# L1 attention: maxima rows issued by GpSimd, and the steps of a slot rearranged

## The diff under test

The DMA that brings the maxima into row 127 of `qD` moves from SyncE's queue to GpSimd's, behind GpSimd's two copies of a slot. The chain that projects sequence t+2 (turn of xn, projection, low half of the queries, copy of the turned queries) starts one step b earlier in each slot. The last steps of t-1 (last weighting, turn, normalising, gate) are each moved one or two steps later, to stand two steps apart, and the turn and normalising of the first half of t move from step 12 to 13.

```diff
--- before.py
+++ after.py
@@ -997,20 +997,10 @@
                     band = slice(ROWS * i, ROWS * i + USED)
                     sp.dma_start(qD[t % 2][band, f, i, :].bitcast(F32), qT[half][band, :, :].bitcast(F32)).then_inc(s[f"qD_loaded{half}"], 16)
 
-            def max_rows(t, half):
-
-                sp.wait_ge(s["mrow_ready"], 2 * t + half + 1)
-                f = slice(2 * half, 2 * half + 2)
-                sp.dma_start(qD[t % 2][LAST:P, f, :, :].rearrange("p g i q -> p (g i) q").bitcast(F32),
-                             mrow[half][:].bitcast(F32)).then_inc(s[f"max_loaded{half}"], 16)
-
             sp.wait_ge(s["rows_zeroed"], 3)
             for t in range(-2, n):
-                if t >= 0:
-                    max_rows(t, 1)
                 if 0 <= t + 1 < n:
                     bands(t + 1, 1)
-                    max_rows(t + 1, 0)
                 if t + 2 < n:
                     bands(t + 2, 0)
 
@@ -1023,6 +1013,14 @@
                 pool.memset(va[k][:, :, :, HD + 1:ROWS], 0.0)
                 pool.memset(va[k][:, :, :, HD:HD + 1], 1.0)
             pool.memset(qD[0][:].bitcast(F32), 0.0).then_inc(s["rows_zeroed"], 1)
+
+            def max_rows(t, par, half):
+
+                pool.wait_ge(s["mrow_ready"], 2 * t + half + 1)
+                pool.sem_inc(s["pturn"], 1)
+                f = slice(2 * half, 2 * half + 2)
+                pool.dma_start(qD[par][LAST:P, f, :, :].rearrange("p g i q -> p (g i) q").bitcast(F32),
+                               mrow[half][:].bitcast(F32)).then_inc(s[f"max_loaded{half}"], 16)
 
             def body(t, par, prev, cur, nxt, pre):
                 if nxt:
@@ -1035,6 +1033,10 @@
                     pool.wait_ge(s["xn_ready"], t + 3)
                     pool.sem_inc(s["pturn"], 1)
                     pool.tensor_copy(Y[:, bass.ds((t + 2) * R, R), 0:D], xn[:]).then_inc(s["y_formed"], 1)
+                if cur:
+                    max_rows(t, par, 1)
+                if nxt:
+                    max_rows(t + 1, 1 - par, 0)
 
             slots(pool, n, body, ahead=2)
 
@@ -1108,44 +1110,43 @@
                         scores(t, par, b)
                     if nxt:
                         form_max(t + 1, 1 - par, b)
-                    if b == 0:
+                    if b == 0 and nxt:
+                        pe.wait_ge(s["kT_ready"], 2 * (t + 1) + 1)
+                        pe.wait_ge(s["qT_ready"], 2 * (t + 1) + 1)
                         if prev:
-                            weigh(t - 1, 1 - par, NG - 1)
-                        if nxt:
-                            pe.wait_ge(s["kT_ready"], 2 * (t + 1) + 1)
-                            pe.wait_ge(s["qT_ready"], 2 * (t + 1) + 1)
-                            if prev:
-                                after(pe, s["y_written"], t - 1)
-                            turn_rows(1)
+                            after(pe, s["y_written"], t - 1)
+                        turn_rows(1)
+                    if b == 1 and prev:
+                        weigh(t - 1, 1 - par, NG - 1)
                     if b == 2 and cur:
                         after(pe, s["on_ready"], 2 * (t - 1) + 1 if prev else 0)
                         turn_max(t, 1)
-                    if b == 3 and prev:
-                        if cur:
-                            pe.wait_ge(s["mrow_ready"], 2 * t + 2)
-                        else:
-                            pe.wait_ge(s["on_ready"], 2 * (t - 1) + 1)
-                        turn_av(t - 1, 1)
-                    if b == 3 and pre:
+                    if b == 2 and pre:
                         pe.wait_ge(s["xn_ready"], t + 3)
                         if nxt:
                             pe.wait_ge(s["kT_ready"], 2 * (t + 1) + 2)
                         for r in range(R):
                             m = pe.transpose(pA[:, 0, r * P:(r + 1) * P], xn[:, r, :], K.ident[:])
                         m.then_inc(s["xn_turned"], 1)
-                    if b == 4 and prev:
-                        pe.wait_ge(s["on_ready"], 2 * t)
-                        for r in range(R):
-                            m = pe.transpose(pC[:, r * P:(r + 1) * P], on[:, r, :], K.ident[:])
-                        m.then_inc(s["on_turned"], 1)
-                    if b == 5 and pre:
+                    if b == 4 and pre:
                         pe.wait_ge(s["xT_ready"], t + 3)
                         if nxt:
                             pe.wait_ge(s["qT_ready"], 2 * (t + 1) + 2)
                         for r in range(R):
                             m = pe.matmul(pA[:, r, 0:WIDTH], xT[:, r * P:(r + 1) * P], wall[:], start=True, stop=True)
                         m.then_inc(s["proj_done"], 1)
+                    if b == 4 and prev:
+                        if cur:
+                            pe.wait_ge(s["mrow_ready"], 2 * t + 2)
+                        else:
+                            pe.wait_ge(s["on_ready"], 2 * (t - 1) + 1)
+                        turn_av(t - 1, 1)
                     if b == 6 and prev:
+                        pe.wait_ge(s["on_ready"], 2 * t)
+                        for r in range(R):
+                            m = pe.transpose(pC[:, r * P:(r + 1) * P], on[:, r, :], K.ident[:])
+                        m.then_inc(s["on_turned"], 1)
+                    if b == 8 and prev:
                         pe.wait_ge(s["onT_ready"], t)
                         pe.matmul(pC[:, 0:seq], wgate[:], onT[:], start=True, stop=True).then_inc(s["gate_done"], 1)
                     if b == 8 and pre:
@@ -1169,7 +1170,7 @@
                         for r in range(R):
                             m = pe.matmul(pA[:, 1, r * P:(r + 1) * P], og[:, r * P:(r + 1) * P], wo[:], start=True, stop=True)
                         m.then_inc(s["attn_done"], 1)
-                    if b == 12 and cur:
+                    if b == 13 and cur:
                         if nxt:
                             pe.wait_ge(s["mrow_ready"], 2 * (t + 1) + 1)
                         elif prev:
@@ -1201,26 +1202,22 @@
                         act.wait_ge(s["scores_done"], k + 1)
                         after(act, s["av_done"], t * H + HG * (b // HG - 1))
                         act.activation(probs[b % PB][:], p2[b % 2][:], ACT.Exp, scale=SM).then_inc(s["exp_done"], 1)
-                    if b == 0 and prev:
-                        act.wait_ge(s["av_done"], H * t)
-                        after(act, s["av_turned"], 2 * (t - 1))
-                        act.copy(av[1][:], pav[:]).then_inc(s["av_ready"], 1)
-                    if b == 1 and nxt:
+                    if b == 0 and nxt:
                         act.wait_ge(s["kq_turned"], 2 * (t + 1) + 2)
                         act.copy(kT[1 - par][:, NG // 2:NG, :], pA[:, 0, :]).then_inc(s["kT_ready"], 1)
                     if b == 2 and cur:
                         act.wait_ge(s["nmax_turned"], 2 * t + 2)
                         after(act, s["max_loaded1"], ROW_DMAS * t)
                         act.copy(mrow[1][:], pC[0:HH, 0:seq]).then_inc(s["mrow_ready"], 1)
-                    if b == 3 and pre:
+                    if b == 2 and pre:
                         act.wait_ge(s["xn_turned"], t + 3)
                         after(act, s["proj_done"], t + 2)
                         act.copy(xT[:], pA[:, 0, 0:seq]).then_inc(s["xT_ready"], 1)
-                    if b == 4 and prev:
-                        act.wait_ge(s["on_turned"], t)
-                        after(act, s["og_ready"], t - 1)
-                        act.copy(onT[:], pC[:, 0:seq]).then_inc(s["onT_ready"], 1)
-                    if b == 5 and pre:
+                    if b == 2 and prev:
+                        act.wait_ge(s["av_done"], H * t)
+                        after(act, s["av_turned"], 2 * (t - 1))
+                        act.copy(av[1][:], pav[:]).then_inc(s["av_ready"], 1)
+                    if b == 4 and pre:
                         act.wait_ge(s["proj_done"], t + 3)
                         after(act, s["qs_ready"], t + 2)
                         act.activation(th[:], pA[:, :, ZC:ZC + H], ACT.Tanh, scale=0.5)
@@ -1234,11 +1231,15 @@
                         act.wait_ge(s["qs_ready"], t + 3)
                         act.copy(twice(qrow, 2), qs[:].rearrange("p r (h a) d -> p (r h) a d", a=1).to_broadcast([P, R * H, 2, HD])).then_inc(s["qhi_ready"], 1)
                     if b == 6 and prev:
-                        act.wait_ge(s["gate_done"], t)
-                        act.activation(tg[:], pC[:, 0:seq], ACT.Tanh, bias=gb[:], scale=0.5).then_inc(s["tg_ready"], 1)
+                        act.wait_ge(s["on_turned"], t)
+                        after(act, s["og_ready"], t - 1)
+                        act.copy(onT[:], pC[:, 0:seq]).then_inc(s["onT_ready"], 1)
                     if b == 8 and pre:
                         act.wait_ge(s["kq_turned"], 2 * (t + 2) + 1)
                         act.copy(kT[par][:, 0:NG // 2, :], pA[:, 0, :]).then_inc(s["kT_ready"], 1)
```

(13 more changed lines are left out.)

## What the kernel has to compute

```python
def _L1_ffn_ref(src, q_w, k_w, v_w, out_w, gate_w, gate_b, scale_w, ...):
    q = (src @ q_w).reshape(b, s, h, hd).transpose(0, 2, 1, 3)   # k, v alike
    scores = jnp.einsum('bhqd,bhkd->bhqk', q, k) / np.float32(np.sqrt(hd))
    scale = jax.nn.sigmoid(jnp.einsum('bhsd,hd->bhs', q, scale_w)) * 2.0
    aw = jax.nn.softmax(scores * scale[..., None], axis=-1)
    out = jnp.einsum('bhqk,bhkd->bhqd', aw, v).transpose(0, 2, 1, 3).reshape(b, s, d)
    gate = jax.nn.sigmoid(out @ gate_w + gate_b)
    attn = out * gate @ out_w
    x = _ln(src + attn, n1_g, n1_b)
    ...                                                          # the experts
...
x = x + 0.5 * _L1_ffn_ref(_layernorm(x), ...)
x = x + _L1_attn_ref(_layernorm(x), ...)
x = x + 0.5 * _L1_ffn_ref(_layernorm(x), ...)
```

## Where the time went without the edit

| | before |
|---|---|
| median of 3 runs | 4006.15 us (4004.3 to 4011.89) |
| profiled execution, its own time | 4013.1 us |
| profiled execution, span | 4010.8 us |
| mean granted TensorE clock | 0.901 |
| TensorE busy over the span | 3214.4 us (80%) |
| VectorE / ScalarE / GpSimd busy | 2750.5 / 1780.7 / 404.6 us |
| TensorE busy from 1900 to 2100 us (in g1a) | 179.55 of 200 us, clock 1.00 |
| VectorE / ScalarE / GpSimd busy there | 140.62 / 128.16 / 6.72 us |

### Its profile

One profiled execution on the slowest core, in us unless ns is written; L12 is line 12 of the kernel. 1 busy time (PEld: TensorE's weight loads), 2 busy tenths in 40 slices (PEclk: granted clock), 3 DMA queues, 4 the chain that ended last, 5 costly groups with the idle time before them and its releaser, 6 DMA issues. The chain is left out here.

```text
span 4010.8 us, 65410 instructions
## 1 busy us (share of the span) xinstructions
PE 3214.4 (80%) x18091; PEld 2246.5 (56%) x18091; DVE 2750.5 (69%) x7513; ACT 1780.7 (44%) x3749; POOL 404.6 (10%) x488
## 2 busy tenths in 40 slices
PE   5999998979999978898898559056489889884680
PEld 3666665556666655666666436044366666654450
DVE  5777776667777766676776736779766677756457
ACT  2333332433333325666666336211156666653452
POOL 0000000000000000000000444000000000005340
PEclk9999998999999988999999569578799999995795
DMA  4333332013333320000000121100000000001212
GB/s 125 113 113 109 113 112 80 0 44 113 116 108 114 113 79 21 19 18 20 19 18 17 52 58 53 48 3 0 8 20 19 20 19 18 19 14 59 60 58 76
DMA packets 188292, 219.43 MB, mean 55 GB/s; under 512 B 34346, under 2 KB 113906, under 8 KB 188146
## 3 DMA queue, kind: packets, MB, share of 16 engines
q1 hardware_dynamic: 176802, 197.20, 17.3%
q0 software_dynamic: 9216, 19.19, 1.3%
q10 hardware_dynamic: 2128, 1.37, 0.1%
HBM read 165.40 MB, written 26.00 MB: 48 GB/s over the span
## 5 line engine op out<-in xcount | busy, mean ns | idle before, releaser
L452 ACT ACTIVATE silu_f<-pg_f 128x512 f32<-128x512 f32 x512 | 306.5, 599 | 727.2 <-PE pg_f L387 726.6
L478 DVE TENSOR_TENSOR gated_f<-silu_f,pu_f 128x512 f32<-128x512 f32 x512 | 350.9, 685 | 278.1 <-PE pu_f L387 194.5
L436 PE MATMUL po_f<-hid_f,wd 128*128 128x512 f32 x1024 | 523.4, 593 | 1.3 <-DVE hid_f L486 1.1
L1274 DVE TENSOR_REDUCE nmax_g2a<-p_g2a 128x2 f32<-128x512 f32 x512 | 348.8, 688 | 156.2 <-PE p_g2a L1061 154.8
L1274 DVE TENSOR_REDUCE nmax_g1a<-p_g1a 128x2 f32<-128x512 f32 x512 | 348.7, 688 | 156.2 <-PE p_g1a L1061 154.9
L486 DVE TENSOR_TENSOR hid_f<-gated_f,wide_f 128x512 f32<-128x512 f32 x512 | 354.4, 692 | 42.6 <-DVE biased_f L535 7.7
L385 PE MATMUL pg_f<-xTh_f,wgh 128*128 128x512 f32 x512 | 367.7, 718 | 0.0
L1203 ACT ACTIVATE probs_g2a<-p_g2a 128x512 f32<-128x512 f32 x512 | 295.2, 597 | 112.9 <-PE p_g2a L1051 112.6
L1203 ACT ACTIVATE probs_g1a<-p_g1a 128x512 f32<-128x512 f32 x512 | 295.2, 597 | 111.7 <-PE p_g1a L1051 111.3
L1061 PE MATMUL p_g1a<-kT_g1a,qD_g1a 127*128 127x256 f32 x1024 | 216.2, 294 | 44.4 <-DMA qD_g1a<-qT_g1a 41.1
L1061 PE MATMUL p_g2a<-kT_g2a,qD_g2a 127*128 127x256 f32 x1024 | 214.8, 292 | 45.1 <-DMA qD_g2a<-qT_g2a 41.5
(11 more groups left out here) (525 smaller groups left out, 6629.6 us busy)
## 6 DMA issues: line engine op xcount, KB each, us to landing
wide_f<-wrow_f SPq DMA_DIRECT2D x1024, 128.0 KB, 2.9
qD_g1a<-qT_g1a SPq DMA_DIRECT2D x256, 48.0 KB
qD_g2a<-qT_g2a SPq DMA_DIRECT2D x256, 48.0 KB
xb_g1e<-moe_sorted SPq DMA_DIRECT2D x72, 66.0 KB, 1.9
xb_g2e<-moe_sorted SPq DMA_DIRECT2D x72, 66.0 KB, 1.9
yg_g1e<-moe_result SPq DMA_DIRECT2D x8, 512.0 KB, 4.1
yg_g2e<-moe_result SPq DMA_DIRECT2D x8, 512.0 KB, 4.1
out_dram<-X SPq DMA_DIRECT2D x1, 4096.0 KB, 15.9
```

What stands on the lines that cost most here:

```text
L436: pe.matmul(po[:], K.wd[:, p, :], hid[p % HB][:], start=(p == 0), stop=(p == pairs - 1)).then_inc(s["down_done"], 1)
L452: act.activation(silu[p % 2][:], pg[p % 2][:], ACT.Silu).then_inc(s["silu_done"], 1)
L478: v.tensor_tensor(gated[p % 2][:], silu[p % 2][:], pu[p % 2][:], ALU.mult).then_inc(s["gated_done"], 1)
L1274: v.tensor_reduce(nmax[:, :, h], p1[h % 2][:], AX.X, ALU.max, negate=True).then_inc(s["nmax_done"], 1)
```

## Timing with the edit

Faster: a run takes 3.8% less time than it did.

The kernel after takes 3853.42 us (median of 4 runs, 3852.7 to 3854.44) against 4009.02 us of the kernel before (4004.3 to 4012.91). That is 155.6 us less; the ratio of the two is 0.9616, with a 95% interval of 0.96 to 0.9631. The forecast was 3926 us with a range of 3880 to 3990 us; the direction held, the gain was nearly twice what was forecast.

What follows compares the result with a forecast made beforehand. The prediction took TensorE as the attention stretch's limit, so slots shrink only by its waits: 2.17 us each, 139 us over 64 slots. Counting 60%, about 80 us, it gave 3926 us likeliest, range 3880 to 3990.

Steps and rivals of the forecast that it cites:

- The order of SyncE's queue holds the bands back: Attention slots: bands of qD wait behind the maxima's DMA on SyncE; moving it removes 1.16 us a slot, 74 us.
- GpSimd's DMA lands in time: Maxima's DMA on GpSimd: lands in 2.2 us, about 1806.1, before the scores at 1807.87, with 1.7 us to spare.
- The small waits go: TensorE's waits for the queries' low half (0.64 us a slot) and copied maxima (0.37 us) should mostly or wholly go.
- the wait for the low half of the queries: TensorE in attention slots: 0.64 us a slot, mostly gone with the low half two steps ahead; up to 41 us.
- the wait for the copied maxima: TensorE in attention slots: 0.37 us a slot, gone as the outputs' turn stands further behind the maxima; 24 us.
- not all of 139 us will show ... I count 60%: Attention stages: a removed wait uncovers the next on VectorE or ScalarE, so about 80 us of 139 us shows.
- The forecast's 2.17 us: TensorE's three waits per attention slot, 1.16, 0.64 and 0.37 us; 139 us over 64 slots in two stages.

## Afterwards

### Why the forecast had the waits right and the size wrong

**Main cause of the measured 156 us.** TensorE is the limit of the attention slots and stood still in about four places of each. Two edits remove these stops. Taking the maxima's DMA out of its place ahead of the bands in SyncE's queue is worth 76 us alone (3932.64 against 4008.97 us). Rearranging the steps is worth 90 us alone (3918.83 us). Together they give 156 us, nearly the sum of 166. A slot went from 21.63 to 19.15 us, TensorE's busy share in mid-stage from 90% to 99%.

**The order of SyncE's queue holds the bands back: right in cause, its size partly luck.** The forecast said that the queries' bands wait in SyncE's queue behind the DMA of the maxima, and put 74 us on it, from 1.16 us a slot in 64 slots. The DMA moved by itself gave 76 us, and the wait fell from 24.4 us to 0.6 us in 450 us of trace. But a steady slot fell by 1.35 us (21.63 to 20.28), which in 64 slots would be 86 us; the stages' first slots gain less, so that each stage fell by about 39 us. The two errors nearly cancel. It is the order and not GpSimd: with all DMAs on SyncE, but the first half's bands of one sequence ahead of the first half's maxima of the sequence before it, the ratio is 0.9623, against 0.9616 with GpSimd. The section DMA Optimizations of the page Perfetto Trace Analysis of the Trainium skill advises balancing DMAs across issuing engines where descriptor generation is the bottleneck. Before the change SyncE's issues of one slot were these (four more bands go out at 1804.74 us, again in 3.26 us):

```profile
1803.95 0.69 SPq L1004 DMA_DIRECT2D qD_g1a<-mrow_g1a  x1
...
1814.18 0.69 SPq L1004 DMA_DIRECT2D qD_g1a<-mrow_g1a  x1
1814.97 3.26 SPq L998 DMA_DIRECT2D qD_g1a<-qT_g1a  x4
```

Eight bands and two rows of maxima took 2 x 3.26 + 2 x 0.69 = 7.9 us of a 21.6 us slot. SyncE's issuing was no bottleneck, and a reorder in its one queue did as well.

**GpSimd's DMA lands in time: right.** Forecast: 2.2 us to land. Measured: the DMA of the maxima is issued 0.59 us after the end of the copy that it waits for, lands 1.7 us after its issue, at about 1808.3 us, and the first scores that read it start at 1810.29 us.

**The small waits go: right in kind.** The forecast gave 41 us to the wait for the low half of the queries, to go because the chain of the coming sequence starts a step earlier, and 24 us to the wait for the copied maxima, to go because the last steps stand further apart. Both went. That each needed its own edit was wrong: with GpSimd's DMAs in place, either edit alone took both out of the matmuls' rows. The chain gave another 86 us (3846.31 us), the last steps another 56 us (3876.63 us). The last steps moved on top of the chain show no gain: 3853.42 us with both has a ratio of 0.9616 (0.96 to 0.9631), 3846.31 us with the chain alone 0.959 (0.9574 to 0.9606). Slots of 19.15 against 18.95 us in the traces lean against them, but the intervals overlap, so a loss isn't shown.

**The step that failed: "not all of 139 us will show ... I count 60%".** The forecast summed three waits of TensorE, 1.16 + 0.64 + 0.37 = 2.17 us a slot, to 139 us in 64 slots, and kept 80 us, because a removed wait would uncover the next one on VectorE or ScalarE. Measured were 156 us. This had two errors.

First, the discount, 59 us: no such wait showed. The DMA moved by itself gave all of the 74 us forecast for its wait. VectorE was busy for 140.62 of 200 us and ScalarE for 128.16, and after the change they show 158.17 and 142.62, still short of full. Of VectorE's 156.2 us of idle time before the maxima of g1a, 154.9 us ended with TensorE. A busy share alone proves little, but the waits agree: after the change no matmul in 450 us of trace waits for another engine. What grew is the time that weight loads of the scores wait for exp, from 10.4 to 29.1 us in those 450 us, with no idle time in the matmuls' rows.

Second, the size: 139 us were no ceiling. By the profile's rows the idle time before a matmul is counted from the end of the one before (1820.54 + 0.40 to 1821.59 us is the row's 0.65 us), while in a stream a row of two matmuls that shows 0.40 us is followed by the next start after 0.24 us. So the cost of a stop is read from start to start, less the spacing without a stop. In the kernel before, the stop for the low half:

```profile
1820.54 0.40 PE L1061 MATMUL p_g1a<-kT_g1a,qD_g1a 127*128 127x256 f32 x2
1821.59 0.33 PE L1071 MATMUL pA_g1a<-ident,krow_g1a 128*128 128x128 f32 x1 [0.65 <-DVE qrow_g1a L1268]
```

and the same pair with GpSimd's DMAs and the chain moved up:

```profile
1819.80 0.40 PE L1063 MATMUL p_g1a<-kT_g1a,qD_g1a 127*128 127x256 f32 x2
1820.24 0.33 PE L1073 MATMUL pA_g1a<-ident,krow_g1a 128*128 128x128 f32 x1
```

1.05 us from start to start became 0.44 us (0.20 us of a stop is left), and where L1061 is followed by a matmul that has nothing to wait for it takes 0.24 us (1820.07 to 1820.31 us in the kernel before): the row's 0.65 us cost 0.81. The stops for the bands and, at the turn of the outputs, for the copied maxima, in the kernel before:

```profile
1807.87 0.49 PE L1051 MATMUL p_g1a<-qD_g1a,kT_g1a 128*128 128x512 f32 x1
1809.57 0.49 PE L1061 MATMUL p_g1a<-kT_g1a,qD_g1a 127*128 127x256 f32 x2 [1.20 <-DMA qD_g1a<-qT_g1a]
...
1813.36 0.50 PE L1061 MATMUL p_g1a<-kT_g1a,qD_g1a 127*128 127x256 f32 x2
1814.28 0.65 PE L1102 MATMUL pC_g1a<-ident,av_g1a 128*128 128x128 f32 x4 [0.43 <-ACT mrow_g1a L1214]
```

and with GpSimd's DMAs and the chain moved up:

```profile
1809.17 0.49 PE L1053 MATMUL p_g1a<-qD_g1a,kT_g1a 128*128 128x512 f32 x1
1809.50 0.51 PE L1063 MATMUL p_g1a<-kT_g1a,qD_g1a 127*128 127x256 f32 x2
...
1813.55 0.40 PE L1063 MATMUL p_g1a<-kT_g1a,qD_g1a 127*128 127x256 f32 x2
1813.99 0.65 PE L1104 MATMUL pC_g1a<-ident,av_g1a 128*128 128x128 f32 x4
```

At the bands, 1.20 us in the row are 1.70 us between the starts, against 0.32 to 0.34 us elsewhere; with the chain moved up that gap is 0.33 us, 1.37 us won. At the turn of the outputs, 0.43 us in the row are 0.92 us between starts, and 0.44 us afterwards; and the turn of `on` (L1139) stood 0.18 us longer than a pair without a stop, with no idle time in the matmul's row at all. So in the slot read 1.37 + 0.61 + 0.48 + 0.18 = 2.64 us were won, against a slot that fell from 21.63 to 18.95 us, 2.68 us. The full change keeps 0.20 us of it back. The forecast's 2.17 us came from the idle rows alone. Taken 64 times, the full change's 21.63 - 19.15 = 2.48 us would be 159 us, and the measured 156 us is a little less, since the first slots of a stage gain less. The same shows in the totals: TensorE's busy time itself fell by 31.3 us (3214.4 to 3183.1) with the same 18091 matmuls, which fits a part of each stop having stood there as busy. The Trainium skill, page Perfetto Trace Analysis, section Tensor Engine Instruction, says that the end of a TensorE instruction in the profile is an estimate and not an observation. The traces here agree as far as they go: a row of 0.40 us is followed by the next start after 0.24 us.

What the runs leave open is why the last steps on top of the chain cost 0.20 us a slot in the trace. There the weight loads of the scores wait longer for exp than with the chain alone (29.1 against 11.6 us in 450 us), but no kernel isolates it. Nor is it shown why the last steps alone leave 30 us more than the chain alone, as the matmuls' rows show no wait in either.

### What to carry to other kernels

Where a DMA whose source comes late stands in a queue ahead of one that is ready, compare the time that the ready one's source is done with the time of its issue; putting it first in the same queue may be all that is needed. Before taking a discount for "the next wait", read what the other engines wait for: here they waited for TensorE, the engine at the limit, and no discount was due. Size a stop of TensorE from the starts of the matmuls on both sides, less the spacing of the same pair without a stop, since here the idle column left out 0.16 to 0.25 us of each stop that it showed and did not show the fourth, of 0.18 us, at all. Multiply by the slots that are steady, not by all.

### What the hardware showed beyond the forecast

TensorE's granted clock stayed at 1.00, its level of 2.4 GHz, in the steady attention stretches, though its busy share there rose from 90% to 99%. A direct DMA of 8 KB issued by GpSimd has an issue of 0.52 us in that engine's row and landed 1.7 us after it, less than the 2.2 us of the indirect ones that the forecast went by; SyncE's issue of the same transfer took 0.69 us.
